# Graph kernel on one core: reordering of the start and of two seams between stages

### What is the reference?

```
# x: 2048x512 f32, adj: 2048x2048 f32 (sparse pattern, weighted), weight: 512x512
w   = (weight - mean(weight)) / std(weight, ddof=1)
wq  = round(clip(w / alpha_w, -1, 1) * 7)              # integers
xq  = round(min(x / alpha_a, 1) * 15)                  # integers
s   = relu((xq @ wq) * (alpha_a / 15) * (alpha_w / 7))
sq  = round(min(s / alpha_a2, 1) * 15)
x1  = layernorm(x + (adj / sf) @ sq * sf * alpha_a2 / 15)
A   = (adj + adj.T) / 2 + I;   d = rowsum(A) ** -0.5
y   = adj @ (d[:, None] * A * d[None, :]) @ x1
out = layernorm(x1 + y)
```

### Which lines change?

Nothing is added to or taken from the computation; the order of work changes in five places. (1) The first 128 rows of x are loaded ahead of the weight, and the first 512 KB of x comes as two loads. (2) VectorE reads the variance sum before it clips x, and clips of x move between the weight's steps; ScalarE makes its first activation, and so its table load, before it waits for the mean. (3) TensorE transposes block 2 of x inside the first `times_w`, and block 3 behind it. (4) The transpositions of strip 0 that stood ahead of `times_q` steps k = 0 to 4 stand ahead of k = 1 to 5. (5) The steps of `group(1)` and `group(2)` change, four row maxima of strip 3 move between the last `at_low` of strip 2, and the second half of strip 3 is loaded ahead of `load_x(8)` instead of behind it. `load_x(8)` waits for `moments(6)`.

```diff
@@ -31,10 +31,9 @@
     J = 4
     NS = NB // J
     H = NB // 2
-    LOADS = [(0, 2), (2, 2), (4, 4), (8, 4), (12, 4)]
+    LOADS = [(0, 1), (1, 1), (2, 2), (4, 4), (8, 4), (12, 4)]
     NZD = NB - J
     NP = NS * H
-    WARM = 45
     WN = F * F
     LEAD = 7
 
@@ -211,12 +210,6 @@
 
         @block.sync
         def _(sp):
-            for c in range(FC):
-                sp.dma_start(wr[:, c, :], w_v[:, c, :]).then_inc(ld_w[c], 16)
-            sp.wait_ge(par_zero, 1)
-            for i, a in enumerate((sf, wgt_alpha, act_alpha, act_alpha2)):
-                sp.dma_start(par[0:1, i:i + 1], a.rearrange("(a b) -> a b", a=1)).then_inc(ld_par, 16)
-
             def load_rows(g):
                 b, n = LOADS[g]
                 sp.dma_start(xr[:, b:b + n, :], x_rows[:, b:b + n, :]).then_inc(ld_x[g], 16)
@@ -251,16 +244,23 @@
                 sp.dma_start(sa[:, n % 2, :, :], adj_pair[p, :, :, G * F:(G + 1) * F]).then_inc(ld_sa[n % 2], 16)
 
             load_rows(0)
+            for c in range(FC):
+                sp.dma_start(wr[:, c, :], w_v[:, c, :]).then_inc(ld_w[c], 16)
+            sp.wait_ge(par_zero, 1)
+            for i, a in enumerate((sf, wgt_alpha, act_alpha, act_alpha2)):
+                sp.dma_start(par[0:1, i:i + 1], a.rearrange("(a b) -> a b", a=1)).then_inc(ld_par, 16)
             load_rows(1)
+            load_rows(2)
             for j in range(2):
                 for h in range(2):
                     load_nat(0, j, h)
-            load_rows(2)
+            load_rows(3)
             for j in range(2, J):
                 for h in range(2):
                     load_nat(0, j, h)
-            load_rows(3)
             load_rows(4)
+            load_rows(5)
+
             def load_half(S, h):
                 for j in range(J):
                     load_nat(S, j, h)
@@ -280,8 +280,8 @@
             load_x(6)
             load_x(7)
             load_half(3, 0)
+            load_half(3, 1)
             load_x(8)
-            load_half(3, 1)
             for m in range(9, NZD + 1):
                 load_x(m)
             for k in range(H - 2):
@@ -481,14 +481,15 @@
                                      scale=eu[:, i:i + 1]).then_inc(uh_done, 1)
 
             act.wait_ge(consts, 4)
+            nc.scalar.activation(wst[:, 4:5], nhalf[:, 0:1], ACT.Copy)
             act.wait_ge(w_step, 1)
             for c in range(FC):
                 nc.scalar.activation(wr[:, c, :], wr[:, c, :], ACT.Identity, bias=wst[:, 3:4]).then_inc(w_mean, 1)
+            weight_int(0)
             x_hi(0)
-            weight_int(0)
             weight_int(1)
+            weight_int(2)
             x_hi(1)
-            weight_int(2)
             weight_int(3)
             x_hi(2)
             for b in range(NB):
@@ -600,12 +601,10 @@
                 nc.vector.tensor_scalar(v, v, pinv[:, ALPHA_A:ALPHA_A + 1], 1.0, ALU.mult,
                                         ALU.min).then_inc(x_clip, blocks)
 
-            dve.wait_ge(par_step, 2)
-            clip_x(0, 1)
             dve.wait_ge(w_tot, 2)
             nc.vector.tensor_scalar(wst[:, 5:6], ps[:, TB + 2, 0:1], WN / (WN - 1.0) / P, None, ALU.mult).then_inc(w_step, 1)
-            clip_x(1, 1)
-
+
+            dve.wait_ge(par_step, 2)
 
             nc.vector.tensor_scalar(c1[:, :], parb[:, ALPHA_A:ALPHA_A + 1], 1.0 / BITS_A,
                                     parb[:, ALPHA_W:ALPHA_W + 1], ALU.mult, ALU.mult).then_inc(par_step, 1)
@@ -743,17 +742,19 @@
                                                in1=deg[:, :], op0=ALU.mult, op1=ALU.add).then_inc(dg_step, 1)
 
             scale_w(0)
+            clip_x(0, 1)
+            level_w(0)
             scale_w(1)
-            level_w(0)
+            scale_w(2)
             level_w(1)
-            scale_w(2)
+            level_w(2)
+            clip_x(1, 1)
+            scale_w(3)
+            level_w(3)
             x_lo(0)
-            scale_w(3)
-            level_w(2)
-            level_w(3)
             clip_x(2, 1)
+            clip_x(3, 1)
             x_lo(1)
-            clip_x(3, 1)
             x_lo(2)
             clip_x(4, 2)
             for b in range(NB):
@@ -805,12 +806,16 @@
             scales(2)
             at_low(2, 0, 1, 2, 3, 4)
             moments(5)
-            at_low(2, 5, 6, 7, 8, 9, 10, 11, 12, 13, 14, 15)
+            at_low(2, 5, 6, 7, 8, 9, 10, 11)
             row_max(3, 0, 0)
+            at_low(2, 12)
             row_max(3, 1, 0)
+            at_low(2, 13)
+            row_max(3, 2, 0)
+            at_low(2, 14)
+            row_max(3, 3, 0)
+            at_low(2, 15)
             moments(6)
-            row_max(3, 2, 0)
-            row_max(3, 3, 0)
 
             moments(7)
             for j in range(J):
@@ -902,7 +907,7 @@
                 for _ in range(n):
                     nc.tensor.transpose(ps[:, TB, 0:P], ident[:, :], ident[:, :])
 
-            keep_warm(WARM // 2)
+            keep_warm(22)
 
             pe.wait_ge(ones_done, 1)
             pe.wait_ge(w_mom, 1)
@@ -911,7 +916,7 @@
             nc.tensor.matmul(ps[:, TB + 1, 0:4], ones, par[:, :], start=True, stop=True).then_inc(par_all, 1)
             pe.wait_ge(w_step, 3)
             nc.tensor.matmul(ps[:, TB + 2, 0:1], ones, wst[:, 2:3], start=True, stop=True).then_inc(w_tot, 1)
-            keep_warm(WARM // 3)
+            keep_warm(15)
 
             def spread(S):
 
@@ -938,8 +943,11 @@
                 for c in range(FC):
                     if b == 0:
                         pe.wait_ge(wi_done, c + 1)
-                    if c == FC // 2 and b + 3 < NB:
-                        turn_x(b + 3)
+                    if c == FC // 2:
+                        if b == 0:
+                            turn_x(2)
+                        elif b + 3 < NB:
+                            turn_x(b + 3)
                     for t in range(2):
                         mm = nc.tensor.matmul(ps[:, b % 2, :], xit[:, b % 4, t, c * P:(c + 1) * P],
                                               wi[:, c, :], start=(c + t == 0), stop=(c == FC - 1 and t == 1))
@@ -963,12 +971,13 @@
                     mm.then_inc(tb_ready, 1)
 
             turn_x(0)
-            keep_warm(WARM // 10)
+            keep_warm(5)
             turn_x(1)
-            keep_warm(WARM // 5)
-            turn_x(2)
+            keep_warm(8)
             for b in range(NB):
                 times_w(b)
+                if b == 0:
+                    turn_x(3)
                 if b == 9:
                     turn(0, 0, 1)
                 if b == 11:
@@ -993,8 +1002,8 @@
 
             pe.wait_ge(s1_free, NB)
             for k in range(NZD):
-                if k < 5:
-                    turn(0, *range(7 + 2 * k, min(9 + 2 * k, NB)))
+                if 0 < k < 6:
+                    turn(0, *range(5 + 2 * k, min(7 + 2 * k, NB)))
                 if k == 8:
                     turn(1, 0, 1)
                 if k == 9:
@@ -1036,8 +1045,8 @@
             def places(steps):
                 return {divmod(s, NB): k for k, s in enumerate(steps)}
 
-            group(1, places([26, 30, 37, 40, 42, 44, 46, 47, 49, 51, 53, 54, 56, 58, 60, 62]))
-            group(2, places([14, 17, 21, 26, 28, 31, 33, 36, 38, 41, 43, 46, 48, 51, 53, 56]))
+            group(1, places([22, 26, 31, 34, 36, 39, 41, 43, 45, 47, 50, 52, 54, 56, 59, 61]))
+            group(2, places([16, 20, 24, 29, 31, 34, 36, 38, 41, 43, 45, 48, 50, 52, 55, 57]))
             group(3, {})
 
             def times_z(n):
```

### Where does the old version spend its time?

How to read it: one execution, slowest core, us unless ns; L and a number is a source line. 1 busy time by engine, 2 the same in 40 slices (tenths; PEclk the granted TensorE clock), 3 DMA queues, 4 the chain that set the end, 5 groups by cost and what they waited for, 6 DMA issues and landing times.

```text
span 541.7 us, 6700 instructions
## 1 busy us (share of the span) xinstructions
PE 524.1 (97%) x2608; PEld 276.7 (51%) x2608; DVE 313.8 (58%) x468; ACT 195.1 (36%) x360; POOL 95.3 (18%) x185
## 2 busy tenths in 40 slices
PE   7899999999799999999999999999999999999996
PEld 6687656556356444444444444444444444444455
DVE  5698687967966865789978978852022121121121
ACT  3596776787675233322333333411011010001000
POOL 2354100554332735100000000000011010010001
PEclk8899999999979999999999999999999999999999
DMA  8900452967621752333233233213013112112111
GB/s 277 398 25 1 152 197 81 337 224 247 234 104 59 277 189 96 100 117 116 89 106 117 80 115 108 88 39 117 0 41 116 40 39 77 40 39 70 47 40 39
DMA packets 27079, 63.34 MB, mean 117 GB/s; under 512 B 2600, under 2 KB 2600, under 8 KB 26920
## 3 DMA queue, kind: packets, MB, share of 16 engines
q1 hardware_dynamic: 24808, 55.58, 30.5%
q0 software_dynamic: 2240, 7.34, 3.6%
HBM read 50.33 MB, written 11.53 MB: 114 GB/s over the span
## 4 chain that ended last, share of the span: by engine, by line
PE 92%; DVE 3%; DMA 2%; SPq 1%; issue 1%; ACT 1%; POOL 0%; POOLq 0%; DVEq 0%
PE ps L1085 31%; PE ps L1062 31%; PE ps L989 19%; PE ps L944 6%; PE ps L961 5%; DMA nat<-in_adj_dram 1%; PE ps L930 1%; DMA at_hi<-in_x_dram 1%; DVE rmax L644 1%; DVE at_lo L634 0%; ACT at_hi L430 0%; SPq L215 0%; DVE at_lo L676 0%; PE ps L921 0%; DVE at_lo L639 0%
## 5 line engine op out<-in xcount | busy, mean ns | idle before, releaser
L1062 PE MATMUL ps<-nat,bb 128*128 128x512 f16 x768 | 165.9, 379 | 0.0
L1062 PEld LDWEIGHTS ps<-nat,bb 128*128 128x128 f16 x768 | 75.1, 98 | 90.6
L696 DVE SCALAR_TENSOR_TENSOR lnb<-ps,c,lnb 128x512 f32<-128x512 f32 x31 | 23.2, 747 | 130.2 <-PE ps L1085 130.2
L989 PE MATMUL ps<-q_u,at_hi 128*128 128x512 f16 x256 | 98.3, 384 | 0.0
L989 PE MATMUL ps<-q_u,at_lo 128*128 128x512 f16 x256 | 98.3, 384 | 0.0
L442 ACT ACTIVATE x1t<-lnb,rv 128x512 f32<-128x512 f32 x31 | 25.2, 813 | 180.4 <-POOL rv L362 180.4
L474 ACT ACTIVATE bb<-sa,dk 128x512 f16<-128x512 f32 x64 | 44.0, 716 | 102.4 <-DVE sa L712 60.4
L1085 PE MATMUL ps<-q_u,at_hi 128*128 128x512 f16 (+1 forms) x272 | 76.7, 366 | 0.0
L1085 PE MATMUL ps<-nat,at_hi 128*128 128x512 f16 (+1 forms) x272 | 76.7, 366 | 0.0
L728 DVE SCALAR_TENSOR_TENSOR bb<-sa,dk,bb 128x512 f16<-128x512 f32 x64 | 47.2, 764 | 30.6 <-ACT bb L474 30.5
L676 DVE SCALAR_TENSOR_TENSOR at_lo<-ps,s_a,at_hi 128x512 f16<-128x512 f32 x64 | 45.3, 748 | 17.9 <-ACT at_hi L430 17.8
(11 more groups left out here) (104 smaller groups left out, 469.3 us busy)
## 6 DMA issues: line engine op xcount, KB each, us to landing
nat<-in_adj_dram SPq DMA_DIRECT2D x32, 512.0 KB, 7.3
sa<-in_adj_dram SPq DMA_DIRECT2D x32, 512.0 KB, 3.6
lnb<-in_x_dram SPq DMA_DIRECT2D x16, 256.0 KB, 3.2
x_scratch<-x1t POOLq DMA_DIRECT2D x16, 256.0 KB, 2.8
lnb<-x_scratch SPq DMA_DIRECT2D x16, 256.0 KB, 2.7
out_dram<-x1t SPq DMA_DIRECT2D x16, 256.0 KB, 2.0
at_hi<-in_x_dram SPq DMA_DIRECT2D x3, 1024.0 KB, 15.3
z_scratch<-bb POOLq DMA_DIRECT2D x12, 256.0 KB, 3.5
```

The source lines that it names most:

```text
L989: mm = nc.tensor.matmul(ps[:, m % J, :], a[:, k, m * P:(m + 1) * P], q_sb[:, k, :], start=(k == 0 and a is at_hi), stop=(k == NB - 1 and a ...
L1062: mm = nc.tensor.matmul(ps[:, u_bank(i), :], bb[:, n % 2, a, kk, j * P:(j + 1) * P], z[:, k, t, :], start=(k == 0 and a + t == 0), stop=(k ...
```

### How fast was the old version?

| | before |
|---|---|
| measured, median of 3 (lowest to highest) | 542.76 us (541.15 to 542.82) |
| profiled execution: its own time / its span | 543.56 us / 541.7 us |
| PE busy | 524.1 us (97%) |
| DVE busy / ACT busy / POOL busy | 313.8 us (58%) / 195.1 us (36%) / 95.3 us (18%) |
| mean granted TensorE clock | 0.987 of full speed |
| waits of PE, longest three lines | 4.3, 2.7 and 1.7 us in total |

### What was predicted before the run?

TensorE (PE) was taken to bound nearly the whole span; 6.4 us at the seam, 1.4 at the start and 0.2 net at times_q sum to 8.0 us won, giving 534.8 us, range 531.5 to 538.5.

### Faster or slower?

The edit saved 0.54% of the run time.

The changed kernel takes 539.95 us, median of 10 (538.88 to 541.49), against 542.88 us, median of 10 (541.15 to 544.50), for the kernel before. The ratio is 0.9946, 95% interval 0.9929 to 0.9962: 2.9 us faster, between 2.1 and 3.9 us by the interval. The profiled execution took 541.49 us with a span of 539.7 us; it was the slowest of the ten.

What follows compares the result with a forecast made beforehand.

Steps and rivals of the forecast that it cites:

- The seam at strip 3: Where spread(3) waits: the 4.3 us wait for strip 3's maximum and 2.1 us of slow matmuls go, 6.4 us won.
- the way to a slower time: ScalarE's row sums and moved row maxima delay strip 3's scaling; spread(1), spread(2) add waits: about 545 us; slower 0.02.
- The earlier spread of strip 2's maximum: spread(2) in group(1), reached earlier, adds a wait with its slow clock; only part of the about 545 us case.
- The start: Start of the kernel: earlier variance and x clip let block 4 of x be transposed sooner, 1.4 us won.
- the prediction's own mark: At the start: transposition of block 4 of x, expected at about 21.1 us instead of 22.56.
- The steps of strip 0: First steps of times_q: the 0.8 us wait for at_lo goes, spread(1) now waits about 1 us; net 0.2 us.

Runs made afterwards that it cites:

- The start alone: Kernel before with only parts 1 to 3 of the change (x loads, early variance read and table load, later transpositions of x): 543.23 us, ratio 1.0011.

### Why was the prediction right in direction and wrong in size?

The prediction gave 534.8 us, 531.5 to 538.5, which is 8.0 us won; the change won 2.9 us (2.1 to 3.9). Ratios below are to the kernel before, and microseconds won are taken from them. The gain comes from the parts of the change for strip 3: alone they took 540.64 us, ratio 0.9938 (0.9915 to 0.9961). Among them the gain needs the second half of strip 3 to be loaded ahead of a load of x that waits for a layernorm step: with that order alone put back TensorE again waited 1.80 us for the maximum of strip 3, and the changed kernel took 542.97 us, 0.9992 (0.9959 to 1.0024), in runs that spread from 539.2 to 546.8 us; that interval meets the changed kernel's (0.9929 to 0.9962) only at its edge. The moved row maxima and the later steps were still in that run and did not win it alone; what they add to the early load was not run. What held the gain to that is ScalarE's order of work: with its three last row sums of strip 3 also moved ahead of a step that waits for GpSimd, the strip 3 parts took 537.51 us, 0.9906 (0.9886 to 0.9927). The two intervals overlap at their edge; the traces tell the two apart, with 2.2 us won without that move and 5.6 us with it between the start of group(1), the multiplication with strip 1, and `times_z`, the matmul stage behind the strips.

- **The seam at strip 3, sized at 6.4 us: the step that failed.** The prediction added TensorE's 4.3 us wait for the largest entry of strip 3 and 2.1 us of slow matmuls behind it, and took both as won once the loads came sooner. That wait did vanish. It had covered a second chain: in the kernel before, ScalarE was done with its other work only 0.81 us before the scale of strip 3 arrived, so the scaling could begin at most 0.81 us sooner unless that work came sooner too. With the strip 3 parts alone (the early load, the four row maxima moved, the later steps), ScalarE scaled the strip from 150.40 us, with no idle time before, although the scale was there at 147.8; counted from the start of group(1) that is only 0.2 us sooner than in the kernel before. TensorE then waited 2.51 us at a later step, and its mean clock in the 8 us around that wait was 0.79, after 4.3 us and 0.61 in the kernel before. With the row sums moved the scaling began at 147.96, that wait went (0.6 us were left three blocks later) and the clock stayed at full speed. The whole seam is worth 5.1 us (4.0 to 6.2) in that kernel, against 6.4 us as predicted and 3.4 us (2.1 to 4.6) without the ScalarE part. The prediction named ScalarE's row sums, but only as the way to a slower time; the 0.81 us stood in the trace.
- **The earlier spread of strip 2's maximum: not in the sum, and no term at all.** The prediction counted it among the ways to a slower time, with no price of its own. It brought a new 2.17 us wait, and the mean granted clock from 118 to 124 us fell to 0.72; that stage lost 3.45 us. With the old steps put back alone the wait went, but the kernel took 541.13 us, 0.9970 (0.9951 to 0.9989), no better: TensorE then waited 2.51 us at strip 3 instead. With two row sums of strip 2 moved on ScalarE that wait went under the same steps, with 0.70 us left three blocks later, and the kernel took 539.26 us, 0.9931 (0.9908 to 0.9954), not clear of the changed kernel's 0.9946; strip 3 waited 1.53 us there. So in these traces the steps decide at which strip TensorE stands, and ScalarE's order decides that it stands. The changed kernel with the row sums of both strips moved was not run.
- **The start, sized at 1.4 us: nothing.** The start alone took 543.23 us, 1.0011 (0.9993 to 1.0028). The prediction measured the old start in one trace, in which x landed late: VectorE's first clip of x began at 10.28 us after 1.76 us of waiting for the load, where another run of the same start code clipped at 9.02 without that wait and transposed block 4 of x, the prediction's own mark, at 20.16 instead of 22.56, sooner than any run of the new start (20.87 to 21.82). What the two traces differ by at the start is a difference between executions, not between kernels.
- **The steps of strip 0, sized at 0.2 us net.** In the trace the 0.8 us wait went, and the wait for the maximum of strip 1, foreseen at about 1 us, was 1.40 us; the lead fell from 2.66 to 1.00 us across it. From the transposition of block 3 of strip 0, where the lead was 1.65 us, the new order lost 0.65 us in this pair of traces. This part was not run alone, so its share of the time is open.
- **What was not foreseen: `times_z` gives some back.** TensorE came to it 3.32 us earlier and then stood 1.09 us for the operand that VectorE makes; ScalarE, whose work feeds it, had moved ahead by 1.5 us only there. The same wait was 0.9 us with the strip 3 parts alone and 1.1 us with the row sums moved, where TensorE came another 3.8 us earlier, so it takes about 1 us and did not eat the gain.

Of the pages, the Trainium skill says in "TensorE: Matmul & The Clock Gate", section "Architectural detail: the array is 16× 32×32, not 1× 128×128", that ScalarE and VectorE take their instructions strictly first in, first out. The trace agrees: with the strip 3 parts alone, three row sums, 3.5 us from 146.88 to 150.40, stood behind 2.69 us of waiting for GpSimd, although VectorE had read their data by 144.96.

### What carries over to other kernels?

When a wait on the bottleneck engine is to be taken away, look at every other engine that must act between this wait and the next use of its result, and read how long each of them idled just before: the smallest of these idle times, here 0.81 us on ScalarE, bounds how much sooner the next step can come as long as the work ahead of it ends when it did, and the rest needs that work moved too. Work that is ready (row sums) belongs ahead of work that waits for another engine in the same in-order queue, even on an engine that is busy 36% of the span. A term read from the first 20 us of a single trace, where transfers are all under way, should be checked in a second execution before it is counted.

### What did the runs show of the hardware that was not expected?

TensorE's clock did not answer to every wait alike. Waits of 2.17 us (kernel after), 2.51 us (strip 3 parts alone) and 4.30 us (kernel before) were followed by matmuls at the lower level, 1.2 GHz (mean granted clock 0.72, 0.79 and 0.61 of the stretches around them), while the stretch from 149 to 157 us stayed at 1.00 with a wait of 1.18 us in the kernel after, of 1.53 us with the row sums of strip 2 moved, and of 1.80 us with the load order put back.

A tiny GpSimd instruction grew while VectorE worked. GpSimd, then VectorE, in the timeline of the kernel after:

```profile
174.67 0.56 POOL L360 TENSOR_TENSOR rv<-rv,nhalf 128x1 f32<-128x1 f32 x1
...
200.56 1.48 POOL L360 TENSOR_TENSOR rv<-rv,nhalf 128x1 f32<-128x1 f32 x1
```

```profile
200.34 1.28 DVE L707 SCALAR_TENSOR_TENSOR sa<-at_hi,inv_a,sa 128x1024 f32<-128x1024 f16 x1 [0.76 <-DMA sa<-in_adj_dram]
```

The same 128x1 power took 0.56 us beside no such instruction and 1.48 us when it began 0.22 us into VectorE's addition of two 128x1024 operands, ending 0.42 us after it. In the kernel before, the 128x1 step behind it (L362) took 1.19 us at 197.80, beside such an addition from 197.57 to 198.86, and 0.27 us at 209.00. The Trainium skill says in "SBUF — State Buffer", section "SBUF: two separate sides", that a GpSimd instruction which reads that memory and a VectorE instruction with two inputs from it lock one pair of ports against each other for a whole instruction. These rows fit that, and no run here took the addition away.
